# A row of its own for the conditions, an earlier counts matmul, and half tiles dealt out anew

### Which function is being tuned?

```python
# x: (64, 32, 512) f32; itok_B_3_7: 64 ids in 3..7; itok_B_0_15: 64 ids in 0..15
# L0_cond_weight: (8, 512, 512); L1_cond_weights: (16, 32, 32)
def L0(x, weight, adapter_ids):            # 8 adapters of 512 x 512
    return einsum('bsi,boi->bso', x, weight[adapter_ids])
def L1(x, condition, weights):             # 16 conditions of 32 x 32
    return einsum('bct,bcd->bdt', x, weights[condition])
x = x + L0(x, L0_cond_weight, itok_B_3_7)
x = x + L1(x, itok_B_0_15, L1_cond_weights)
```

### Which lines change?

The conditions' row is loaded into a tile of its own by a DMA of ScalarE's queue, ahead of the table's. VectorE and GpSimd wait for it instead of `head` when they load conditions into registers, and VectorE does so before the keys. `onehot` is computed before the first block, `lowest` after the second, and the counts matmul goes from behind natural tile 3 to behind the positions' matmul. The warm-up is eight matmuls and a half one instead of seven and two. Of the trio's second halves, ScalarE now moves two and VectorE one. In the last output tiles (`step_from`), ScalarE copies the finished product out before it prepares the parts of later tiles.

```diff
-WARM_UP, AFTER_POS = 7, 2
+WARM_UP = 8
...
+        cond_sb = sb("cond_sb", [1, BATCH], I32)
...
         def two_conds(n, which, first):
-            return fours(which, head_sb[:, H_COND:H_COND + BATCH], SLOTS * n + first, CONDS - 1, SLOTS // 2)
+            return fours(which, cond_sb[:], SLOTS * n + first, CONDS - 1, SLOTS // 2)
...
-            pool.wait_ge(head_landed, 16)
+            pool.wait_ge(cond_landed, 16)
             cond = two_conds(0, ENG.Pool, 0)
...
         def _(act):
+            act.dma_start(cond_sb[:], head[0:1, H_COND:H_COND + BATCH]).then_inc(cond_landed, 16)
             act.dma_start(tab_sb[0:CH, :], tab).then_inc(tab_landed, 16)
...
-            def step(t, start, new):
+            def parts_ahead(t, start, new):
                 if t + 2 < MAX_TILES:
                     u_high(t + 2, start)
                 if t + 3 < MAX_TILES:
                     hi_of(t + 3, new)
+                    return numbers(ENG.Activation, t + 3)[0]
+                return None, None
+
+            def step(t, start, new):
+                ahead = parts_ahead(t, start, new)
                 z_out(t)
-                return numbers(ENG.Activation, t + 3)[0] if t + 3 < MAX_TILES else (None, None)
+                return ahead
 
             def step_from(t, start, new, to):
-                ahead = step(t, start, new)
+                z_out(t)
+                ahead = parts_ahead(t, start, new)
                 store_rest(t, to)
...
-            act.wait_ge(trio_ready, 5)
-            moved_half(nc.scalar.copy, 1, 1, at[SLOTS:]).then_inc(act_half_moved, 1)
+            for i in (1, 2):
+                act.wait_ge(trio_ready, 4 + i)
+                moved_half(nc.scalar.copy, i, 1, at[SLOTS * i:SLOTS * (i + 1)]).then_inc(act_half_moved, 1)
             hi_first(CHUNKS - 1)
...
+            dve.wait_ge(cond_landed, 16)
+            cond = two_conds(0, ENG.DVE, 2)
             dve.wait_ge(head_landed, 16)
             mark(v.tensor_scalar(key_own[:], head_i(H_ADAPTER), float(BATCH), head_f(H_ROW), ALU.mult, ALU.add))
             keyed = mark(v.scalar_tensor_tensor(key_all[:], head_i(H_ALL, BATCH), float(BATCH), head_f(H_SLOT, BATCH),
                                                 ALU.mult, ALU.add))
-            v.tensor_reduce(lowest[:], head_i(H_ALL, BATCH, 1), AX.X, ALU.min).then_inc(lowest_ready, 1)
+            identified = mark(v.tensor_copy(id_own[:], head_i(H_ADAPTER)))
             after(keyed)
             v.scalar_tensor_tensor(before[:], key_all[:], key_own[:], ones([BATCH, BATCH]), ALU.is_gt, ALU.mult,
                                    accum_out=n_later[:]).then_inc(before_ready, 1)
-            cond = two_conds(0, ENG.DVE, 2)
+            adapter_no = head_f(H_SLOT, ADAPTERS)
+            after(identified)
+            v.tensor_scalar(onehot[:], adapter_no, id_own[:], None, ALU.is_equal).then_inc(onehot_ready, 1)
             dve.wait_ge(blocks_zeroed, 4)
...
-            dve.wait_ge(trio_ready, 6)
-            moved_half(v.tensor_copy, 2, 1, at_last).then_inc(dve_half_moved, 1)
...
-            warm(WARM_UP)
+            warm(WARM_UP, STEPS)
 
             pe.wait_ge(col_set, 1)
             pe.wait_ge(before_ready, 1)
             nc.tensor.matmul(z_ps[0][0:1, 0:BATCH], col_32[:], before[:]).then_inc(pos_ps_ready, 1)
+            pe.wait_ge(onehot_ready, 1)
+            nc.tensor.matmul(z_ps[1][0:BATCH, 0:ADAPTERS], ones([BATCH, BATCH], BF16), onehot[:]
+                             ).then_inc(counts_ready, 1)
...
-            warm(AFTER_POS)
+            warm(1, STEPS // 2)
             for n in range(TRIO[0]):
                 mix(n)
-                if n == COUNTS_AFTER:
-                    counts()
```

More of the change, by code:

```diff
@@ L45 @@
 BY_DVE = tuple(range(BY_BOTH)) + tuple(n for n in range(NAT) if n not in BY_POOL)
-EYE_AFTER, COUNTS_AFTER, ROWS_AFTER = 3, 3, 6
+EYE_AFTER, ROWS_AFTER = 3, 6
 FIRST_AFTER = 13
@@ L137, in build @@
         head_landed = sem("head_landed")
+        cond_landed = sem("cond_landed")
         eye_zeroed = sem("eye_zeroed")
@@ L209, in conds @@
         def conds(n, which, count=1):
-            return fours(which, head_sb[:, H_COND:H_COND + BATCH], SLOTS * n, CONDS - 1, SLOTS * count)
+            return fours(which, cond_sb[:], SLOTS * n, CONDS - 1, SLOTS * count)
         def two_conds(n, which, first):
-            return fours(which, head_sb[:, H_COND:H_COND + BATCH], SLOTS * n + first, CONDS - 1, SLOTS // 2)
+            return fours(which, cond_sb[:], SLOTS * n + first, CONDS - 1, SLOTS // 2)
         def ones(shape, dt=F32):
@@ L511, in _ @@
                 if n == TO_ACT[-2]:
-                    at = fours(ENG.Activation, pos_row, SLOTS * TRIO[0], ROWS - CH, 2 * SLOTS)
+                    at = fours(ENG.Activation, pos_row, SLOTS * TRIO[0], ROWS - CH, 3 * SLOTS)
                     hi_first(2)
@@ L530, in _ @@
             (_, new), (start, following) = numbers(ENG.Activation, 0, 2)
-            act.wait_ge(act_half_moved, 3)
-            act.wait_ge(dve_half_moved, 3)
+            act.wait_ge(act_half_moved, 4)
+            act.wait_ge(dve_half_moved, 2)
             u_high(1, start)
@@ L587, in _ @@
             slot(1, 3, cond[1]).then_inc(dve_block, 1)
[L588 to L592, removed]
+            v.tensor_reduce(lowest[:], head_i(H_ALL, BATCH, 1), AX.X, ALU.min).then_inc(lowest_ready, 1)
+            mark(v.tensor_copy(cols[:, 2:3], head_f(H_BATCH)))
             mark(v.tensor_scalar(below[:], adapter_no, id_own[:], None, ALU.is_lt))
@@ L704, in _ @@
             low_half(0).then_inc(u_lo_half, 1)
-            dve.wait_ge(act_half_moved, 3)
-            dve.wait_ge(dve_half_moved, 3)
+            dve.wait_ge(act_half_moved, 4)
+            dve.wait_ge(dve_half_moved, 2)
             v.tensor_copy(high[:, halves(1)], raw[:, halves(1)]).then_inc(u_hi_rest, 1)
@@ L736, in _, with warm @@
         def _(pe):
-            def warm(times):
+            def warm(times, columns):
                 for _ in range(times):
-                    nc.tensor.matmul(u_ps[U_BANKS - 1][:], ones([P, P], BF16), ones([P, STEPS], BF16))
-            warm(WARM_UP)
+                    nc.tensor.matmul(u_ps[U_BANKS - 1][:, 0:columns], ones([P, P], BF16), ones([P, columns], BF16))
+            warm(WARM_UP, STEPS)
             pe.wait_ge(col_set, 1)
@@ L781, in mix_trio @@
                     mixed(n, range(CHUNKS // 2, CHUNKS), trio_bank(i, 1)).then_inc(trio_ready, 1)
-            def counts():
-                pe.wait_ge(onehot_ready, 1)
-                nc.tensor.matmul(z_ps[1][0:BATCH, 0:ADAPTERS], ones([BATCH, BATCH], BF16), onehot[:]).then_inc(counts_ready, 1)
             def rows():
```

### What did one profiled run look like?

How to read it: one execution, slowest core, us unless ns; L and a number is a source line. 1 busy time by engine, 2 the same in 40 slices (tenths; PEclk the granted TensorE clock), 3 DMA queues, 4 the chain that set the end, 5 groups by cost and what they waited for, 6 DMA issues and landing times.

```text
span 74.3 us, 2178 instructions
## 1 busy us (share of the span) xinstructions
PE 68.5 (92%) x359; PEld 56.3 (76%) x359; DVE 39.7 (53%) x124; ACT 46.0 (62%) x124; POOL 28.5 (38%) x69
## 2 busy tenths in 40 slices
PE   5989999999989999999999999999999999999600
PEld 2249999999958888888888888888888888888300
DVE  3349888689896899618921330793693330300000
ACT  2955898879876994389463365975976245305320
POOL 6558878889908999970019000000000000000000
PEclk9999999999999999999999999999999999999995
DMA  0599999999999514539984444344354444522522
GB/s 0 182 292 397 391 401 358 341 380 391 408 414 417 232 45 109 124 87 204 334 287 124 102 110 111 95 108 106 84 132 106 115 106 106 142 75 74 141 64 86
DMA packets 7921, 14.46 MB, mean 195 GB/s; under 512 B 1664, under 2 KB 2240, under 8 KB 7904
## 3 DMA queue, kind: packets, MB, share of 16 engines
q1 hardware_dynamic: 7280, 12.78, 54.0%
q0 software_dynamic: 288, 1.05, 4.7%
q10 hardware_dynamic: 336, 0.46, 1.9%
HBM read 9.56 MB, written 4.72 MB: 192 GB/s over the span
## 4 chain that ended last, share of the span: by engine, by line
PE 86%; DMA 3%; issue 2%; DVE 2%; DVEq 1%; ACT 1%; ACTq 0%
PE z_ps L808 36%; PE u_ps L808 29%; PE u_ps L759 18%; DMA head_sb<-head 3%; ACT z_tile L468 1%; PE rows_ps L759 1%; PE slots_ps L759 1%; PE z_ps L759 1%; DVE u_lo L689 1%; DVEq L189 1%; ACTq L189 0%; DVE u_raw L240 0%; DVE key_own L571 0%; PE rows_ps L791 0%; DVE key_all L572 0%
## 5 line engine op out<-in xcount | busy, mean ns | idle before, releaser
L648 DVE TENSOR_TENSOR u_lo<-u_raw,u_hi 128x512 fp32r<-128x512 f32 x17 | 12.2, 724 | 17.8 <-ACT u_hi L481 17.0
L360 POOL TENSOR_TENSOR w_raw<-w_raw,eye_sb 128x128 f32<-128x128 f32 x20 | 13.2, 687 | 8.1 <-DMA w_raw<-w 7.8
L481 ACT CAST u_hi<-u_raw 128x512 fp32r x19 | 11.8, 621 | 5.5 <-PE z_ps L808 3.7
L759 PE MATMUL u_ps<-blocks,x_all 128*128 128x128 f32 x116 | 13.9, 278 | 0.2 <-DVE blocks L223 0.2
L759 PEld LDWEIGHTS u_ps<-blocks,x_all 128*128 128x128 f32 x116 | 13.3, 192 | 0.8 <-DMA x_all<-x 0.7
L808 PE MATMUL z_ps<-w_hi,u_lo 128*128 (+1 forms) x40 | 11.1, 392 | 0.2 <-DVE u_lo L689 0.2
L633 DVE TENSOR_TENSOR w_lo<-w_raw,w_hi x16 | 10.8, 736 | 0.9 <-ACT w_hi L459 0.7
L808 PE MATMUL z_ps<-w_hi,u_hi 128*128 (+1 forms) x40 | 11.1, 392 | 0.0
L808 PE MATMUL z_ps<-w_lo,u_hi 128*128 (+1 forms) x40 | 11.0, 390 | 0.0
L468 ACT COPY z_tile<-u_ps 128x512 f32<-128x512 f32 x8 | 4.7, 586 | 9.4 <-PE u_ps L808 9.4
L223 POOL TENSOR_TENSOR blocks<-tab_sb 32x32 f32<-32x32 f32 x36 | 9.1, 252 | 3.7 <-ACT tab_sb L428 1.3
(11 more groups left out here) (81 smaller groups left out, 50.2 us busy)
## 6 DMA issues: line engine op xcount, KB each, us to landing
out<-z_tile SPq DMA_DIRECT2D x66, 64.0 KB, 1.6
x_all<-x SPq DMA_DIRECT2D x14, 256.0 KB, 4.6
w_raw<-w SPq DMA_DIRECT2D x6, 512.0 KB, 7.1
w_raw<-w SPq DMA_DIRECT2D x4, 256.0 KB, 5.8
w_raw<-w POOLq DMA_DIRECT2D x2, 512.0 KB, 5.7
x_all<-x SPq DMA_DIRECT2D x4, 128.0 KB, 6.0
out<-z_tile ACTq DMA_DIRECT2D x6, 64.0 KB, 2.1
tab_sb<-tab ACTq DMA_DIRECT2D x1, 68.0 KB, 1.9
```

The source lines that it names most:

```text
L360: nc.gpsimd.tensor_tensor(at, at, ident, ALU.add).then_inc(eye_added, 1)
L481: nc.scalar.copy(by_chunk(u_hi[:, t % U_RING, :]), u_raw[:, :, bass.ds(start, P)]).then_inc(u_hi_ready, 1)
L648: v.tensor_tensor(by_chunk(u_lo[:, t % U_RING, :]), u_raw[:, :, bass.ds(start, P)], by_chunk(u_hi[:, t % U_RING, :].bitcast(F32)), ALU.sub ...
L759: last = nc.tensor.matmul(result[:, c * P:(c + 1) * P], x_all[:, n, c * P:(c + 1) * P], blocks[:, n, :])
```

### What were the times without the change?

| | |
|---|---|
| time, median of 3 | 76.15 us |
| the profiled execution's own time | 76.5 us |
| its span in the trace | 74.3 us |
| TensorE busy | 68.5 us (92%) |
| ScalarE, VectorE, GpSimd busy | 46.0, 39.7, 28.5 us |
| granted TensorE clock, mean | 0.987 |
| TensorE's share of the chain that ended last | 86% |
| stretch of the natural tiles | 5.00 to 20.25 us, TensorE busy all 15.25 us |
| DMA from 5.00 to 20.25 us | 383 GB/s |

### What did the forecast say?

TensorE sets the time from first natural tile to last product, so gains come only before, in the gap behind the trio, and after: 0.25 + 0.12 + 0.15 + 0.25 = about 0.75 us, giving 75.4 us, range 74.9 to 76.1.

### Faster or slower?

New time over old: 1.0049, so close to no change.

The change made the kernel a little slower. Over 22 executions of each, side by side, the median went from 76.5 to 76.95 us; the ratio is 1.0049, with a 95% interval of 1.0029 to 1.0070. The prediction was 75.4 us with a range of 74.9 to 76.1, so the time lies outside it, on the other side of the kernel before. The prediction counted its gain of 0.75 us from the 76.15 us of three runs; counted from the median of 76.5 it would have been 75.75 us, still 1.2 us under what was measured. Executions over 1.5% above the fastest of their kernel (two of the 22 after) stand in the medians but not in the ratios and intervals.

The account below looks back on a forecast made before the run.

Parts of the forecast that it names:

- the start of the natural tiles: Ahead of the first natural tile: blocks some 0.4 us earlier, tile at about 4.75 us, not 4.99; 0.25 us gained.
- The other side: Conditions' DMA delays table's copies; GpSimd's blocks for tiles 0, 2 late; TensorE stalls about 1 us: 76.6 us; no own chance.
- The warm-ups: Ahead of the first tile: one costs about 0.43 us; with eight the positions' matmul comes at about 4.4 us, not 3.99.
- The counts matmul: In the stream of natural tiles: this matmul leaves it, 0.12 us more gained.
- The trio: TensorE's gap behind it: low part some 0.4 us sooner, second half's high part waits for ScalarE; 0.15 us net gain.
- The end: Behind the last product: copy out up to 0.5 us sooner, ScalarE's stores get part only; 0.25 us gained.

Follow-up runs that it names:

- the execution of 78.02 us: Traced run of the changed kernel with the table's DMA ahead of the conditions' row in ScalarE's queue; median 76.73 us, ratio 1.0017 (0.9984 to 1.0049).

### Why was the prediction wrong?

**The main cause.** The conditions' small DMA, placed ahead of the table's in ScalarE's queue, made the table late, and GpSimd's blocks hang on copies of the table. Added alone to the kernel before, with nobody reading it, that DMA made it slower by a ratio of 1.0044 (1.0002 to 1.0087), as much as the whole change (1.0049, 1.0029 to 1.0070). With no DMA added and the table merely issued at 1.44 us instead of 0.88, the ratio was 1.0103 (1.0064 to 1.0142). With that DMA taken out, the conditions read from `head` and VectorE's keys first as before, and all else of the change left in, it was 0.9974 (0.9939 to 1.0009), below the whole change's interval.

**The step that failed: the start of the natural tiles.** The prediction said the blocks would be made 0.4 us earlier and the first tile would begin at about 4.75 us, a gain of 0.25. Its sum priced the wait for the conditions and left out that the table, too, was an input of the blocks and had just lost its place. VectorE was indeed ready for its blocks 0.4 us earlier (at 4.04 us; before, it began them at 4.46), but the table was not there. In the profiled executions the table's copies began at 4.20 us instead of 2.81: 0.57 of the 1.39 us because the issue came later (1.45 against 0.88), the rest because the landing took 2.73 us against 1.9. The first tile began at 5.42, not 4.99. Tile 2 began at 8.07; before, two tiles took 16 passes of 0.12 us (3.84 us for 32), which puts it at about 4.99 + 1.92 = 6.91. So some 1.16 us were lost by tile 2. By the start of the last twelve passes of the natural tiles (18.74 before, 19.68 after) it was 0.94: the stream without the counts matmul had given back the rest.

**The other side was named and left out of the sum.** The prediction's one sentence for the slower side had this mechanism: the conditions' DMA delays the table's copies, GpSimd's blocks come late for tiles 0 and 2, TensorE stalls by about 1 us, and the time is 76.6 us. That is what the trace shows, at the same two tiles. Its 76.6 even lies as far above 76.15 as 76.95 above 76.5; but the gains that it set off were not the ones found, so the match in size is partly luck. The prediction put no time on the table's delay, and gave this side no chance of its own: its 0.07 was for slower by over 1%, which 76.6 is not. Two things make up the delay, the later issue and a slower landing. Landing was not fixed: it took 1.9 us when the table was issued at 0.88, ahead of the loads of x, and 2.13, 2.4, 2.47 and 2.73 us in four kernels that issued it at 1.44 to 1.46, with x issued from 1.52 on. One of the four had no other DMA ahead of the table in its queue, so the later issue is enough.

The Trainium skill, in "DMA: Bandwidth & Descriptors", section "Issuing engines are not separate DMA queues", says that DMAs from different engines run on the same 16 DMA engines and interleave, and that issuing from several engines saves only sequencer time, "usually small relative to the DMA itself". The traces agree with the first half: the table, on ScalarE's queue, landed later when x was being issued on SyncE's. On the second half the measurement decides: 0.53 us of issue beside a landing of 2.73 is the smaller part, but it lay on the path to the first block. The same page, "Latency and other measured facts", has the access latency of HBM rise with load; the landing times of the table go that way, but no run here separates latency from queueing.

**The warm-ups were read rightly, but what follows them was mis-sized.** The prediction put the positions' matmul at about 4.4 us behind eight warm-ups, and it came at 4.42. Behind it the counts matmul and the half warm-up were to leave room for a first tile at 4.75. In the one execution where the blocks were ready in time (the change with the old order at the end, its table landing after 2.13 us) TensorE went from the half warm-up straight to the first tile, at 4.89 us: 0.10 us before the 4.99 of the kernel before, not 0.25. Its first sixteen passes then took 2.33 us, against 2.10 in the changed kernel and 2.07 with the DMA alone, so even the 0.10 was lost by the second tile. The first of these passes came 0.31, 0.21 and 0.20 us apart and those behind them 0.11, and that trace's record of the full granted clock (2.4 GHz) begins at 5.59 us, against 4.15 in the kernel before. So these first passes seem to have run at the lower of the two clocks, 1.2 GHz; no run tests it.

**The counts matmul: mis-sized to the good side.** The prediction took the 0.12 us that the chain lists for it. From the first tile's start to the small matmuls behind the 56th pass it took 6.83 us in the kernel before (4.99 to 11.82) and 6.57 with the counts ahead of the tiles and the table in time (5.13 to 11.70). TensorE's work differs there in the counts matmul alone, so 0.26 us were gained in the stream.

**The trio: predicted 0.15 us, found none.** From the start of the last twelve passes of the natural tiles to the end of the first two products it took 7.63 us before (18.74 to 26.37) and 7.68 after (19.68 to 27.36); with the table in time (the kernel without the conditions' DMA, keys first) it took 7.69 (18.62 to 26.31). The wait in the middle of the first product went, as forecast. But one of about the same worth came ahead of it, for the high part that ScalarE makes. The prediction had ScalarE late for the second half only. Yet ScalarE loads the places of its half tiles into registers ahead of the first one, and with three half tiles instead of two that load took 0.79 us instead of 0.57. It began to move the first half 1.4 to 1.5 us behind the first of its passes in four kernels with the new shares (0.91 in the execution of 78.02 us, of a fifth), and 1.0 to 1.2 us behind it in four with the old. The longer load is 0.22 us of the difference; the rest is open.

**The end: right in kind, mis-sized and not steady.** Predicted 0.25 us. In the profiled pair the copy out came 0.48 us closer to the last product (0.51 to 0.03), and the cast behind it did not hold back the end: from the copy's start to the span's end it is 3.9 us in both. But in the executions of three other kernels the old order lagged by 0.03, 0.13 and 0.74 us. Applied alone to the kernel before, the new order gave a ratio of 0.9982 (0.9952 to 1.0011), and the change without it 1.0028 (1.0002 to 1.0054), not slower than with it. What it is worth on the median is therefore not settled. That it hid half of the table's loss holds for the profiled pair alone.

### What carries over to other kernels?

Before a DMA is put ahead of another, list everything that reads the one behind: its slot in the issuing queue is part of the path, and here its landing grew, too, once bulk loads were issued beside it. An input that several engines share (here a table that is copied on before GpSimd can use it) can have less slack than the row that overtakes it, however small that row is. A wait that a change removes should be followed to the next one on the same engine: at the start it was the table and then TensorE's own warm-ups, in the trio the moves of the engine that took the work over. And work handed to another engine brings its register loads along, which may stand ahead of more than the work itself.

### What had not been expected of the hardware

The issue of a 256-byte row took ScalarE's queue 0.53 us, more than the 0.38 to 0.43 us of the 68 KB table. A pair of 64 KB store issues on the same queue took 0.80 to 1.66 us, in programs with the same stores; with the old order at the end the last copy out was the later, the longer they took. And the first loads of conditions into VectorE's registers cost 0.87 us where nothing hid them: with them ahead of the keys the keys began at 4.04 us, with them behind the keys at 3.17, in two otherwise equal kernels. On ScalarE one load of eight places took 0.54 to 0.57 us and one of twelve 0.78 to 0.80.
